# Earlier roots and folds, another order in routing, and own banks for attention's last two tiles

**Trace summary.** How to read it: one execution, slowest core, us unless ns; L and a number is a source line. 1 busy time by engine, 2 the same in 40 slices (tenths; PEclk the granted TensorE clock), 3 DMA queues, 4 the chain that set the end, 5 groups by cost and what they waited for, 6 DMA issues and landing times. The chain is left out here.

```text
span 1239.7 us, 19627 instructions
## 1 busy us (share of the span) xinstructions
PE 1158.4 (93%) x5353; PEld 719.7 (58%) x5353; DVE 978.7 (79%) x3409; ACT 814.3 (66%) x1346; POOL 844.5 (68%) x960
## 2 busy tenths in 40 slices
PE   6999979998999999999999999999999996679967
PEld 5888864444555555455555555555555554648866
DVE  6999965678788888888888888888888887856446
ACT  2444432666788878878878887887887875525335
POOL 4777761135777777777777777777777776657774
PEclk9999999999999999999999999999999998669779
DMA  2000005000000200200200200200200020436563
GB/s 96 2 1 2 2 2 199 1 1 0 1 1 1 101 1 1 101 1 1 101 1 0 101 1 0 101 1 1 103 5 1 1 85 1 75 78 205 160 192 86
DMA packets 43036, 56.12 MB, mean 45 GB/s; under 512 B 13701, under 2 KB 32615, under 8 KB 42928
## 3 DMA queue, kind: packets, MB, share of 16 engines
q1 hardware_dynamic: 35760, 43.05, 11.2%
q0 software_dynamic: 7168, 11.81, 3.3%
HBM read 40.94 MB, written 24.66 MB: 53 GB/s over the span
## 5 line engine op out<-in xcount | busy, mean ns | idle before, releaser
L685 PE MATMUL bank<-xt,wf 128*128 128x512 f32 x512 | 251.8, 594 | 2.3 <-DVE c_fourth L1125 1.2
L807 PE MATMUL bank<-c_second,wf 128*128 128x512 f32 x512 | 230.2, 592 | 1.4 <-DVE c_fifth L1199 1.4
L929 ACT ACTIVATE c_second<-bank,wf 128x512 f32<-128x512 f32 x256 | 167.8, 681 | 54.6 <-PE bank L685 54.2
L807 PEld LDWEIGHTS bank<-c_second,wf 128*128 128x128 f32 x512 | 96.7, 190 | 121.3 <-issue 121.3
L449 POOL TENSOR_TENSOR c_ln_rstd<-c_ln_var,mhalf 128x4 f32<-128x4 f32 x128 | 135.7, 1060 | 10.0
L1425 POOL TENSOR_TENSOR c_first<-c_first 128x512 f32<-128x512 f32 x64 | 81.4, 1272 | 66.0 <-ACT c_first L978 64.8
L456 DVE TENSOR_SCALAR base<-bank,c_ln_mv,c_ln_rstd 128x128 f32<-128x128 f32 x256 | 87.4, 404 | 45.0 <-POOL c_ln_rstd L449 41.6
L456 DVE TENSOR_SCALAR c_third<-c_third,c_ln_mv,c_ln_rstd 128x128 f32<-128x128 f32 x256 | 99.6, 451 | 29.1 <-POOL c_ln_rstd L449 26.6
L1447 POOL TENSOR_TENSOR c_third<-c_third,xt 128x512 f32<-128x512 f32 x64 | 84.0, 1312 | 55.1 <-ACT c_third L1015 55.0
L1463 POOL TENSOR_TENSOR c_third<-c_third,base 128x512 f32<-128x512 f32 x64 | 81.2, 1269 | 36.1 <-ACT c_third L940 36.0
L685 PEld LDWEIGHTS bank<-xt,wf 128*128 128x128 f32 x512 | 82.5, 191 | 37.2 <-issue 32.4
(11 more groups left out here) (228 smaller groups left out, 2785.6 us busy)
## 6 DMA issues: line engine op xcount, KB each, us to landing
contrib<-zeros SPq DMA_DIRECT2D x32, 512.0 KB, 5.5
c_first<-in_wgu SPq DMA_DIRECT2D x32, 192.0 KB, 2.4
c_first<-in_wd SPq DMA_DIRECT2D x32, 96.0 KB, 3.2
wf<-in_w SPq DMA_DIRECT2D x8, 258.0 KB, 2.9
wf<-in_w SPq DMA_DIRECT2D x8, 256.5 KB, 3.0
xt<-in_xt SPq DMA_DIRECT2D x8, 256.0 KB, 5.0
rows<-base SPq DMA_DIRECT2D x8, 256.0 KB, 5.3
out<-c_third SPq DMA_DIRECT2D x32, 64.0 KB, 2.2
```

What stands on the lines that cost most here:

```text
L685: pe.matmul(b_h[j % 2][:], k.wf1[:, g % 2, j * P:(j + 1) * P], k.xt[:, at(c)], start=True, stop=True).then_inc(hp_done, 1)
L807: mm = pe.matmul(b_g[:], k.wf2[:, g % 2, j * D:(j + 1) * D], h[:, c % 2, j, :], start=j == 0, stop=j == NF - 1)
L929: act.activation(h[:, c % 2, j, :], b_h[j % 2][:], ACT.Gelu_apprx_tanh, bias=k.wf1[:, g % 2, FF + j:FF + j + 1]).then_inc(hg_done, 1)
```

**Starting point.**

- median of 3 runs: 1240.99 us (1238.81 to 1243.21)
- profiled execution: 1241.36 us, span 1239.7 us
- TensorE (PE) busy: 1158.4 us, 93%
- VectorE (DVE) busy: 978.7 us, 79%
- GpSimd (POOL) busy: 844.5 us, 68%
- ScalarE (ACT) busy: 814.3 us, 66%

**Task.**

```python
def _layernorm(x, axis=-1, eps=1e-05):
    m = jnp.mean(x, axis=axis, keepdims=True)
    v = jnp.var(x, axis=axis, keepdims=True)
    return (x - m) / jnp.sqrt(v + eps)

# attention (16 heads of 8, each token attends over its own heads)
Q, K, V = ((x @ W.T).reshape(b, s, h, hd) for W in (Wq, Wk, Wv))
scores = jnp.einsum('bshd,bstd->bsht', Q, K) / math.sqrt(hd)
out = jnp.einsum('bsht,bstd->bshd', jax.nn.softmax(scores, -1), V).reshape(b, s, dm) @ Wfc.T

# feed-forward, weights int32 times 1/127, 128 -> 384 -> 128
h = jax.nn.silu(x @ wg.T) * (x @ wu.T);  out = h @ wd.T

# 8 blocks of linear attention and a 128 -> 512 -> 128 feed-forward
for i in range(NUM_BLOCKS):
    Q = fmap(x @ Wq[i] + bq[i]); K = fmap(x @ Wk[i] + bk[i]); value = x @ Wv[i] + bv[i]
    KV = jnp.einsum('nsh,nsh->nh', K, value); Ksum = jnp.sum(K, axis=1)
    V = Q * KV[:, None, :] / (Q * Ksum[:, None, :] + EPS_ATTN)
    x = _ln(gelu(V @ Wo[i] + bo[i]) + x, ln1_s[i], ln1_b[i])
    x = _ln(gelu(gelu(x @ W1[i] + b1[i]) @ W2[i] + b2[i]) + x, ln2_s[i], ln2_b[i])

# mixture of 64 experts, top 8 per token, at most 64 tokens an expert, in token order
topk_w, topk_ids = jax.lax.top_k(jax.nn.softmax(x @ router_w.T, -1), K)
pos = jnp.cumsum(onehot, axis=0)[jnp.arange(N), flat_e] - 1
valid = pos < C
...
contrib = y[safe] * (flat_w * valid)[:, None]
out = jax.ops.segment_sum(contrib, tok, num_segments=T) + (jax.nn.silu(sg) * su) @ ws_down

# the whole
x = _layernorm(x + attention(x)); x = _layernorm(x + ffn(x))
x = _layernorm(x + blocks(x));    x = _layernorm(x + experts(x))
```

**Modification.** In attention, the output projections of tiles 30 and 31 go to banks of the query, key and value products, and the transpose back of tiles 29 to 31 is issued behind the next tile's projection. The conversion of the feed-forward weights from integers moves from the start of the second program into VectorE's step 33 of the first, in place in their own buffer. In the blocks GpSimd takes the root of the second norm ahead of the shift of the kept residual, and in routing it does the residual sum and the root ahead of its half of the payload. VectorE does the one-hot product of the high digit ahead of the second norm's statistics, and the smallest value of a chunk where it else waits. The normalisers of the last two chunks stand ahead of a one-hot product, one and two places earlier than before. TensorE issues the fold ahead of all shared products.

```diff
--- before.py
+++ after.py
@@ -179,7 +179,9 @@
         st, mv, var, rstd, nmr, xn = (sb("st", [P, 2, 6]), sb("mv", [P, 2, 2]), sb("var", [P, 2, 1]),
                                       sb("rstd", [P, 2, 1]), sb("nmr", [P, 2, 1]), sb("xn", [P, 2, D]))
 
-        b_qkv, b_turn, b_sc, b_o, b_y = k.ps[0:4], k.ps[4], k.ps[5], k.ps[6], k.ps[7]
+        b_qkv, b_turn, b_sc, b_o = k.ps[0:4], k.ps[4], k.ps[5], k.ps[6]
+        LONE = 2
+        b_y = lambda t: k.ps[7] if t < NT - LONE else b_qkv[(t - 2) % 4]
         x_here = [sem(f"x_here{c}") for c in range(NC)]
         (qkv_done, copy_done, prodv_done, prodp_done, turn_done, turn_sb, score_done, topped, shift_done, exp_done, den_done,
          rden_done, en_done, pvv_done, pvp_done, ot_done, ot_sb, fc_done, stat_done, aggr_done, var_done, rstd_done, nmr_done,
@@ -236,7 +238,7 @@
                         mm = pe.transpose(b_sc[:, cols], st_sb[:, t % 2, cols], k.ident[:])
                     mm.then_inc(score_done, 1)
                 t = s - 4
-                if ok(t):
+                if ok(t) and t + 1 < NT - LONE:
                     pe.wait_ge(xn_done, t + 1)
                     if t >= 1:
                         pe.wait_ge(xt_done, t)
@@ -252,10 +254,18 @@
                 t = s - 3
                 if ok(t):
                     pe.wait_ge(ot_sb, t + 1)
+                    if t >= NT - LONE:
+                        pe.wait_ge(pvv_done, t - 1)
+                    elif t >= 1:
+                        pe.wait_ge(xn_done, t)
+                    pe.matmul(b_y(t)[:, 0:D], o_t[:, t % 2, :], k.wfc[:], start=True, stop=False)
+                    pe.matmul(b_y(t)[:, 0:D], k.xt0[:, at(t)], k.ident[:], start=False, stop=True, is_transpose=True).then_inc(fc_done, 1)
+                t = s - 4
+                if ok(t) and t + 1 >= NT - LONE:
+                    pe.wait_ge(xn_done, t + 1)
                     if t >= 1:
-                        pe.wait_ge(xn_done, t)
-                    pe.matmul(b_y[:, 0:D], o_t[:, t % 2, :], k.wfc[:], start=True, stop=False)
-                    pe.matmul(b_y[:, 0:D], k.xt0[:, at(t)], k.ident[:], start=False, stop=True, is_transpose=True).then_inc(fc_done, 1)
+                        pe.wait_ge(xt_done, t)
+                    pe.transpose(b_turn[:, 0:TILE], xn[:, t % 2, :], k.ident[:]).then_inc(back_done, 1)
 
         @block.scalar
         def _(act):
@@ -296,7 +306,7 @@
                     act.wait_ge(nmr_done, t + 1)
                     if t >= 2:
                         act.wait_ge(back_done, t - 1)
-                    act.activation(xn[:, t % 2, :], b_y[:, 0:D], ACT.Identity, bias=nmr[:, t % 2, :],
+                    act.activation(xn[:, t % 2, :], b_y(t)[:, 0:D], ACT.Identity, bias=nmr[:, t % 2, :],
                                    scale=rstd[:, t % 2, :]).then_inc(xn_done, 1)
 
         @block.vector
@@ -320,7 +330,7 @@
                 t = s - 4
                 if ok(t):
                     dve.wait_ge(fc_done, t + 1)
-                    dve.bn_stats(st[:, t % 2, :], b_y[:, 0:D]).then_inc(stat_done, 1)
+                    dve.bn_stats(st[:, t % 2, :], b_y(t)[:, 0:D]).then_inc(stat_done, 1)
                 t = s - 1
                 if ok(t):
                     dve.wait_ge(topped, t + 1)
@@ -353,6 +363,9 @@
                     if t >= 2:
                         dve.wait_ge(en_done, t - 1)
                     dve.reciprocal(rden[:, t % 2, :], den[:, t % 2, :]).then_inc(rden_done, 1)
+                if s == NT + 1:
+                    dve.wait_ge(k.wffn_in, 16)
+                    dve.tensor_scalar(k.wffn[:].bitcast(F32), k.wffn[:], 1.0 / 127.0, None, ALU.mult)
 
         @block.gpsimd
         def _(pool):
@@ -564,12 +577,12 @@
         low = sb("low", [P, NT])
         side = sb("side", [P, NC, TPC, SIDE])
         mask = side[:].bitcast(BF16)[:, :, :, 2 * E:3 * E]
-        fw = side[:].rearrange("p c j w -> p (c j w)")[:, 0:3 * HIDDEN]
+        fw = k.wffn[:].bitcast(F32)
         fh = fourth[:].rearrange("p (r j w) -> p r j w", r=2, j=NJ)
         fs = pair(part(sixth, 0, 2))
         B = Norm(nc, ctx, sem, "c_ffn", b_fwd, b_back, k.eps5, kept, NC, pair(part(fifth, 0, 2)))
-        (fw_done, proj_done, fsilu_done, fh_done, down_done, ffn_ready, copied) = map(
-            sem, "fw_done proj_done fsilu_done fh_done down_done ffn_ready copied".split())
+        (proj_done, fsilu_done, fh_done, down_done, ffn_ready, copied) = map(
+            sem, "proj_done fsilu_done fh_done down_done ffn_ready copied".split())
         got_mask = got.bitcast(BF16)[:, :, 2 * (D + E):2 * (D + E) + E]
 
         diag, tab = sb("diag", [P, NG * P], BF16), sb("tab", [P, PAIRS])
@@ -712,7 +725,6 @@
                                        start=(t == 0 and g == 0), stop=(t == NT - 1), skip_group_check=True)
                     mm.then_inc(tab_done, 1)
 
-            pe.wait_ge(fw_done, 1)
             for s in range(-HEAD, FROM + ROUTE):
                 r = s - FROM
                 if i := item(s, 0):
@@ -865,8 +877,6 @@
 
             pe.wait_ge(x_ready, N)
             pe.wait_ge(zt_done, NC)
-            for c, part in early[:2]:
-                shared(c, part)
             pe.wait_ge(prep, DIAG)
             pe.wait_ge(made_done, 12)
             dg = diag[:].rearrange("p (g b m q) -> p g b m q", b=8, m=HALF // 2, q=2)
@@ -875,7 +885,7 @@
                     mm = pe.matmul(d_fold[:, 0:PAIRS].rearrange("p (g m) -> p g m", m=HALF // 2), fold[:, b, :], dg[:, :, b, :, q],
                                    start=(b == 0 and q == 0), stop=(b == 7 and q == 1))
             mm.then_inc(fold_mm, 1)
-            for c, part in early[2:]:
+            for c, part in early:
                 shared(c, part)
 
             for s in range(EXPERTS):
@@ -1131,8 +1141,14 @@
                     done(dve, L1.y_ready, s, A_WO + 1)
                     dve.tensor_tensor(chunks(g1), chunks(b_g[:]), column(g, 0), ALU.add).then_inc(zb_done, 1)
 
-            dve.wait_ge(k.wffn_in, 16)
-            dve.tensor_scalar(fw, k.wffn[:], 1.0 / 127.0, None, ALU.mult).then_inc(fw_done, 1)
+            def normaliser(c):
+                dve.wait_ge(e8_done, c + 1)
+                if c >= 1:
+                    dve.wait_ge(rden_done, c)
+                dve.tensor_reduce(den[:], e8[:, c, :, :], AX.X, ALU.add).then_inc(den_done, 1)
+                dve.wait_ge(den_done, c + 1)
+                dve.reciprocal(side[:, c, :, SIDE - 1], den[:]).then_inc(rden_done, 1)
+
             for s in range(-HEAD, FROM + ROUTE):
                 r = s - FROM
                 shape = [P, TPC * NG, 8, HALF]
@@ -1232,6 +1248,16 @@
                                       lo_of[:].rearrange("p (b e) -> p b e", e=HALF).unsqueeze(1).to_broadcast(shape),
                                       lo[:].rearrange("p j (g e) -> p (j g) e", e=HALF).unsqueeze(2).to_broadcast(shape),
                                       ALU.is_equal).then_inc(lo_hot, 1)
+                if r == NC + 1:
+                    normaliser(NC - 2)
+                    normaliser(NC - 1)
+                if (c := of(r, 2, NC)) is not None:
+                    if c >= 3:
+                        dve.wait_ge(tab_done, (c - 2) * TPC)
+                    dve.tensor_tensor(hot_hi[:, c % 3, :, :].rearrange("p j (g b e) -> p (j g) b e", b=8, e=HALF),
+                                      hi_of[:].rearrange("p (b e) -> p b e", e=HALF).unsqueeze(1).to_broadcast(shape),
+                                      fl[:, c % 2, :, :].rearrange("p j (g e) -> p (j g) e", e=HALF).unsqueeze(2).to_broadcast(shape),
+                                      ALU.is_equal).then_inc(hi_hot, 1)
                 if i := item(s, A_N2):
                     n, g, c = i
                     norm_stats(dve, k, L2, n, c)
@@ -1246,13 +1272,8 @@
                                       ALU.mult, ALU.add).then_inc(x1_done, 1)
                 if chunk(s, 0) is None:
                     out_bias(s)
-                if (c := of(r, 2, NC)) is not None:
-                    if c >= 3:
-                        dve.wait_ge(tab_done, (c - 2) * TPC)
-                    dve.tensor_tensor(hot_hi[:, c % 3, :, :].rearrange("p j (g b e) -> p (j g) b e", b=8, e=HALF),
-                                      hi_of[:].rearrange("p (b e) -> p b e", e=HALF).unsqueeze(1).to_broadcast(shape),
-                                      fl[:, c % 2, :, :].rearrange("p j (g e) -> p (j g) e", e=HALF).unsqueeze(2).to_broadcast(shape),
-                                      ALU.is_equal).then_inc(hi_hot, 1)
+                if (c := of(r, 2, NC)) is not None and item(s, A_N2):
+                    dve.tensor_reduce(low[:, tiles(c)], fl[:, c % 2, :, :], AX.X, ALU.min).then_inc(low_done, 1)
                 if i := item(s, A_N2):
                     n, g, c = i
                     norm_apply(dve, k, L2, n, c)
@@ -1278,15 +1299,10 @@
                     dve.wait_ge(top_done, 2 * c + 2)
```

(27 more changed lines are left out.)

**Estimate beforehand.** TensorE was taken as the limit over most of the span, so gains could come only where it waits: seam -0.9 and -0.3, routing -2.5, fold -1.0, sum -4.7 us, giving 1236.3 us, range 1231.0 to 1241.0.

**Effect.** Run time went down by 1.5%.

The changed kernel takes 1223.01 us, median of four runs (1221.68 to 1223.65), against 1241.07 us of the kernel before beside it (1238.81 to 1243.21): ratio 0.9851, 95% interval 0.9837 to 0.9865, faster by 18.1 us. The prediction said 1236.3 us, faster by 4.7 us, and a range of 1231.0 to 1241.0 us that doesn't hold the measured time. The profiled execution of the changed kernel has a span of 1221.1 us.

A forecast was written before the change was run, and what follows sets the result against it.

The forecast's parts named there:

- The step that failed: Blocks: GpSimd's root ahead of the shift may shorten a VectorE wait, but VectorE doesn't end an item; nothing counted.
- The rest of the sum: Outside the blocks: the gains forecast for the seam, routing and the fold, together -4.7 us.
- The seam: Behind attention: weights' conversion moves into the drain's VectorE gaps, -0.9 us; last tiles' transposes back behind the projection, -0.3 us.
- The last two tiles' own banks: End of attention: transpose back goes behind the projection, but ScalarE's copy order lets new banks free little, -0.3 us.
- Routing: Last mixed steps: new order removes about 3.0 us of VectorE's root waits, later payload returns 0.5 us; -2.5 us.
- Fold: Before the first gather: earlier normalisers advance the side rows' write, fold precedes two shared products, which come later; -1.0 us.
- The rival of a reduced clock in routing: Routing: later payload and shared chain keep TensorE's clock reduced longer, experts start later, 1245 us; chance of slower 0.06.

**Why the prediction was wrong.**

**The step that failed: no gain was counted for the blocks.** The prediction read that TensorE works 398.06 of 400 us there and that VectorE isn't what ends an item, and counted nothing for the root of the second norm ahead of the shift of the kept residual. That move alone, put into the kernel before, took it from 1240.52 to 1225.56 us (ratio 0.9880, 0.9859 to 0.9901), and the changed kernel with only the shift put back took 1237.32 us. So the main cause of the measured 18.1 us is this: with the shift ahead, GpSimd's root came 1.24 us later in every second item, VectorE waited 1.31 us for it before it applied the norm, TensorE's transposes back came 0.29 us late, its value product 0.43 us and the product behind it 0.52 us, and 27 such items of the 64 (a block's work on 512 tokens each) cost 14.1 us. The time from the first to the last item was 765.97 us before, 751.85 us after, 751.83 us with the one move alone and 765.94 us with the shift put back.

**The rest of the sum came out by luck.** Outside the blocks the two profiles differ by 4.4 us, close to the 4.7 us forecast, but the seam between attention and the feed-forward stage lost time where 1.2 us were to be gained, and routing with the fold gained 6.4 us where 3.5 were forecast.

**Why the page hid it.** Of the 0.52 us that TensorE lost in a long item only 0.12 us stood between two spans as a gap; the rest lay inside spans, which in these rows overlap and can hold a wait, so TensorE showed as busy for most of it. The kernel before had 398.06 busy us and 1405 matmuls between 400 and 800 us, the changed one 400.00 busy us and 1441 matmuls. By the group of the value product alone:

```profile
L740 PE MATMUL bank<-xt,wqkv 128*128 128x512 f32 x128 | 68.8, 619 | 0.1
```

```profile
L752 PE MATMUL bank<-xt,wqkv 128*128 128x512 f32 x128 | 65.7, 595 | 0.1
```

The same 128 products took 619 ns each before and 595 ns after, with 0.1 us of idle time in both. The Trainium skill, on the page "Perfetto Trace Analysis", section "Identifying the Most-Contended Engine", says that busy time of matmuls is no good measure of how near TensorE is to its limit, since they are pipelined, and names the weight loads' busy time as one that serves better. The traces agree: in that stretch the weight loads go from 208.33 to 214.30 us, by 2.9%, close to the 2.6% more matmuls. Three marks in the profile before told of it: successive items took 11.66 and 12.17 us in turn, the 1.94 us that were missing from 400 busy us were 17 gaps at one and the same place, and VectorE idled 41.6 us for GpSimd's root ahead of its application of the norm to that buffer (4.1 us after):

```profile
L456 DVE TENSOR_SCALAR base<-bank,c_ln_mv,c_ln_rstd 128x128 f32<-128x128 f32 x256 | 87.4, 404 | 45.0 <-POOL c_ln_rstd L449 41.6
```

**The seam: forecast -1.2 us, measured +1.7 us (+0.4 to +1.7 us in five kernels with the conversion moved).** The conversion of the weights was to vanish in a gap of VectorE's in the drain of attention, where its last tiles run out. The gap was there, and TensorE's wait ahead of the first feed-forward product fell from 2.19 to 1.29 us as forecast. But GpSimd's root for tile 29 ran beside the conversion and took 1.05 us for 0.55, and that root was what the drain waited for. TensorE then stood still for 2.24 us instead of 1.57, and its next 16 transposes took 3.55 us at a granted clock of 0.52, almost all of it the lower of its two levels, 1.2 GHz, where they had taken 1.91 us at full clock. From VectorE's last large product in attention to the first product behind the seam it took 11.76 us before, 12.70 us after, and 11.75 us with the conversion put back. The Trainium skill, on the page "SBUF — State Buffer", section "Who interferes with whom", says that VectorE's `tensor_scalar` can run in a mode that takes the port pair shared with GpSimd, and that whichever of the two issues first then holds the pair for its whole instruction while the other stands still. The trace agrees on the end, the root's at 176.17 us, 0.04 us behind the conversion's, but not on the order: by its rows the root began first, at 175.12 us, and the conversion at 175.38. That the shared ports are the reason is therefore not shown; that the conversion beside it makes the root longer is. To the first item of the blocks, which hangs on the clock behind the seam too (0.70 before and 0.50 after over the 5 us from the first feed-forward product on), it was 44.73 us before, 46.41 us after and 44.86 us with the conversion put back; other kernels with the conversion in the drain had 45.12 to 46.45 us there. In the totals, 1221.32 us with the conversion put back for 1223.01, the intervals of the ratios overlap. The last two tiles' own banks were to bring 0.3 us; with them and the conversion late the stretch was 11.75 us for 11.76, so nothing.

**Routing: forecast -2.5 us, measured about -3.2 us.** The mechanism was right. With routing's old order put back, the time from the last item of the blocks to the first gather grew from 110.1 to 113.4 us, and VectorE's waits were back. What freed it was read too narrowly: VectorE's three waits for the root in the steps that mix the last items with routing fell only from 1.19, 2.42 and 1.76 us to 1.21, 1.21 and 1.10 us, 1.9 us in all and 1.2 us of it in the first two, where 3.0 us were forecast for these two. Its waits for the transposes ahead of the statistics, which now are filled with the one-hot product, fell as well, from 1.75 and 1.63 us to 0.61 and 0.58 us, 2.2 us in all.

**Fold: forecast -1.0 us, measured about -2.3 us to the first gather.** With two shared products put back ahead of the fold the first gather came 2.3 us later against the last item, and the kernel took 1227.40 us for 1223.01. The prediction read that a write of the side rows (what routing adds to the tokens' rows) ends behind the list of tokens and holds up the first gather. That was right for the kernel before: the last such write was issued at 1094.61 us and landed 5.2 us later, the gather began 0.7 us behind that, and 1.86 us behind the end of the list. But where these writes have landed by the end of the list, the gather follows 1.0 us behind it (so in four of the five kernels with the fold first, and with the two products put back), so the write held it up by only 0.9 us; with the root ahead of the shift as the only change it was 2.87 us behind the list, so 1.9 us. What the term left out is the list: once the writes come sooner, the list sets the gather, and the fold's place moves it by more than 2 us.

**The rival of a reduced clock in routing** (1245 us) didn't come: over the 20 us ahead of the first gather the granted clock was 0.59 before and 0.60 after, and the stretch became shorter.

**What to carry to other kernels.**

A TensorE that is 99.5% busy can still wait in every second item: compare the steps of successive items and the number of matmuls in a fixed stretch, and follow any short wait of another engine (here 1.31 us of VectorE for GpSimd) to the TensorE instruction behind it before calling it free. In an in-order queue, an instruction that nobody waits for soon belongs behind the one whose result is awaited; moving one such sum of 1.27 us was worth 14 us in 64 items. Before work is moved into a gap of VectorE, look at what GpSimd does in that gap: if the chain runs through GpSimd there, the gap isn't free.

**What the runs showed of the hardware.**

Beside VectorE's conversion of 0.75 us, GpSimd's root of one value per partition took 1.05 or 1.06 us in each of five kernels, and 0.55 us in each of the three without the conversion there. Over the last 16 transposes of attention TensorE's granted clock was 0.52 to 0.64 in the profile of each of those five: they took 2.85 to 3.55 us, 3.55 us behind a wait of 2.24 us in the changed kernel and 3.44 us behind one of 2.07 us in the kernel that kept the one bank and the old order for the last tiles. They took 1.91 us, at full clock, in each of the three others, behind a wait of 1.57 us in the kernel before and of 1.73 us with the conversion put back. And the stretch from the first gather to the end varied between 139.0 and 142.1 us, one profile each, among five kernels that have the same instructions there, which is as much as the 2 or 3 us that an order in routing is worth: such an order is read from its own stretch of the trace.
